# A two-layer attention and expert kernel on eight cores: a norm moved into the attention stage, two weight slots loaded ahead, wider first loads, and other banks and orders

**Trace summary.** One profiled execution on the slowest core, in us unless ns is written; L12 is line 12 of the kernel. 1 busy time (PEld: TensorE's weight loads), 2 busy tenths in 40 slices (PEclk: granted clock), 3 DMA queues, 4 the chain that ended last, 5 costly groups with the idle time before them and its releaser, 6 DMA issues. The chain is left out here.

```text
span 599.6 us, 10023 instructions; the slowest of 8 cores (590.7 to 599.6 us)
## 1 busy us (share of the span) xinstructions
PE 518.1 (86%) x3300; PEld 461.2 (77%) x3300; DVE 380.3 (63%) x1038; ACT 308.4 (51%) x780; POOL 246.0 (41%) x307
## 2 busy tenths in 40 slices
PE   1476899999999999999889847789999995889995
PEld 1455888889888898898778737789999994467773
DVE  4574778566686876868765534545797665456541
ACT  2365667585685886857755402236543431124551
POOL 1107279253395765957541122222232322214450
PEclk9999899999999999999999985979999998889987
DMA  3762100200202002010010115997876730000000
GB/s 106 193 138 70 36 1 1 87 3 1 89 2 79 11 1 88 2 37 1 2 35 1 36 39 174 205 253 273 270 257 231 241 97 1 0 2 1 1 2 14
DMA packets 24379, 46.19 MB, mean 77 GB/s; under 512 B 3465, under 2 KB 17169, under 8 KB 24329
## 3 DMA queue, kind: packets, MB, share of 16 engines
q1 hardware_dynamic: 24329, 45.56, 25.8%
HBM read 45.34 MB, written 0.22 MB: 76 GB/s over the span
## 5 line engine op out<-in xcount | busy, mean ns | idle before, releaser
L1630 PE MATMUL e_psU<-e_xt,e_w_raw 128*128 128x212 f32 x448 | 93.8, 356 | 5.1 <-DVE e_gf L1772 5.1
L1630 PEld LDWEIGHTS e_psU<-e_xt,e_w_raw 128*128 128x128 f32 x448 | 81.4, 198 | 6.4 <-DVE e_gf L1772 5.0
L1847 POOL TENSOR_TENSOR e_gl<-e_gf,e_gh 128x212 fp32r<-128x212 f32 x56 | 36.7, 656 | 101.7 <-ACT e_gh L1710 101.7
L701 ACT ACTIVATE l_pth<-l_psP 128x480 fp32r<-128x480 f32 (+2 forms) x104 | 50.6, 535 | 42.4 <-PE l_psP L555 42.3
L693 ACT ACTIVATE l_pr<-l_pr,l_nm 120x964 f32<-120x964 f32 (+4 forms) x56 | 56.0, 1001 | 26.6 <-DVE l_nm L848 26.3
L854 DVE TENSOR_TENSOR l_ptl<-l_psP,l_pth 128x480 fp32r<-128x480 f32 (+2 forms) x104 | 59.6, 611 | 5.5 <-ACT l_pth L701 5.4
L848 DVE CUSTOM_DVE_ANT_0 l_pr<-l_psS,g_mask 120x964 f32<-120x964 f32 (+3 forms) x48 | 55.2, 1149 | 5.7 <-PE l_psS L67 5.6
L65 PE MATMUL l_psO<-l_pth,l_vh 128*128 128x240 f32 (+1 forms) x192 | 56.5, 294 | 1.9 <-DVE l_ptl L854 1.9
L65 PE MATMUL l_psS<-l_kh,l_qh 128*120 128x512 f32 (+4 forms) x104 | 42.9, 413 | 15.4 <-DVE l_nm L848 12.5
L65 PE MATMUL l_psJ<-l_wh,l_xh 128*128 128x256 f32 (+2 forms) x148 | 50.7, 343 | 5.0 <-ACT l_vraw L661 4.2
L67 PE MATMUL l_psO<-l_pth,l_vl 128*128 128x240 f32 (+1 forms) x192 | 53.1, 277 | 0.0
(11 more groups left out here) (249 smaller groups left out, 1378.3 us busy)
## 6 DMA issues: line engine op xcount, KB each, us to landing
e_w_raw<-in_w_experts SPq DMA_DIRECT2D x28, 768.0 KB, 5.0
c_w_raw<-in_w_experts SPq DMA_DIRECT2D x8, 384.0 KB, 5.4
c_raw<-in_w_qkv_c SPq DMA_DIRECT2D x8, 328.0 KB, 5.2
l_wraw<-in_w_qkv_b SPq DMA_DIRECT2D x4, 512.0 KB, 6.5
l_woraw<-in_w_o_b SPq DMA_DIRECT2D x4, 512.0 KB, 4.2
l_wraw<-in_w_qkv_a SPq DMA_DIRECT2D x4, 512.0 KB, 5.1
l_woraw<-in_w_o_a SPq DMA_DIRECT2D x4, 512.0 KB, 3.6
c_lr<-in_lora SPq DMA_DIRECT2D x3, 448.0 KB, 16.6
```

The costliest lines, as they stand in the source:

```text
L701: act.activation(split_probs(pth, s, b), bank_of(s, b), ACT.Copy).then_inc(pt_hi, 1)
L1630: mm = pe.matmul(psU[n % NU][:, j * NS:(j + 1) * NS], W.raw[:, i % W.ring, c:c + P], xt[:, k, :], start=k == 0, stop=k == KT - 1)
L1847: pool.tensor_tensor(gl[:, n % G4, :], gf[:, n % G4, :], gh[:, n % G4, :].bitcast(F32), ALU.subtract).then_inc(g_lo, 1)
```

**Old kernel.**

- measured time, median of three runs: 602.2 us (600.0 to 602.22)
- profiled execution, its span (slowest core): 599.6 us (cores: 590.7 to 599.6)
- PE busy: 518.1 us (86%)
- DVE / ACT / POOL busy: 380.3 / 308.4 / 246.0 us
- attentions of layer 0: 0 to 353 us
- experts of layer 0: 353 to 507 us
- layer 1: 507 to 599.6 us

**Computes.**

```python
x = L0_attn_x                                   # (1, 1024, 256)
xn = _layernorm(x)
s = _L0_attn_ref(xn, ...)                       # 16 heads, 4 KV heads, D = 128, norm of q and k, RoPE, causal
g = _silu(_L0_ffn_ref(xn, ...))                 # a block of its own:
    # h = rmsnorm(x, ln_w); attention (16/4 heads, RoPE, causal); x2 = o @ wo + residual
    # h = rmsnorm(x2, ff_ln_w); logits = h @ gate_w; top 2 of 8 experts, softmax of the two
    # out = x2 + sum_e we[:, e] * ((silu(h @ w1[e]) * (h @ w3[e])) @ w2[e])        FF = 896
x = x + s * g
xn = _layernorm(x)
s = _L1_attn_ref(xn, ...)                       # window of 64 keys and 32 front keys
g = _silu(_L1_ffn_ref(xn, ...))                 # 8 experts, 256 wide, with low-rank adapters, top 2
x = x + s * g
```

**Patch.** In the first stage the loads of x's own rows take 128 rows where they can (122 before), x is normed in three batches instead of two, and the second part of the first weights is requested before the wait for x and split later. The norm of x2, its transposes and its copies move from the head of the expert stage into steps 36 to 39 of the attention stage (the second branch's x2 is complete after group 3; the groups of the other attention are running there). Two slots of expert weights, the norm's gains and the router's weights are loaded in that stage too; the expert stage adds two more slots to the same ring, and its router products move behind the first steps of the experts. The adapters are loaded at other places of the ring's order. In group 1 the first four products take three banks in turn. From step 50 on VectorE masks before its other work. In layer 1, products 1 and 2 have banks of their own, the router is cut into five pieces placed at five steps, gated rows have four buffers instead of two, both final projections stand behind the last tile, and the output is stored in three parts.

```diff
+    def more_slots(self, S, n):
+
+        raw = S.sb("w_more", [P, n, self.GB * self.BLOCK])
+        self.slots += [raw[:, j, :] for j in range(n)]
+        self.loaded += [S.sem(f"w_loaded{self.ring + j}") for j in range(n)]
+        self.ring += n
...
-    AT_START = {"PRODUCT": (-12, -11, -10, -9, -8, -7), "COPY": (-11, -10, -9, -8, -7, -7), "STAT": (-9, -7, -6, -5), "NORM": (-7, -6, -5, -4), "ROPE": (-6, -4, -3, -2), "TURN": (-5, -4, -2, -2), "SPLIT": (-3, -1, 0, 1)}
-    V_SPLIT, V_LOW, W_SPLIT = -2, -1, (-15, -13)
+    AT_START = {"PRODUCT": (-12, -11, -10, -9, -8, -7), "COPY": (-11, -10, -9, -8, -7, -6), "STAT": (-9, -7, -6, -5), "NORM": (-7, -6, -5, -4), "ROPE": (-8, -6, -5, -4), "TURN": (-7, -5, -4, -1), "SPLIT": (-5, -4, -3, 0)}
+    AT_SECOND = {"PRODUCT": {4: -7, 5: -6}, "COPY": {4: -6, 5: -5}}
+    V_SPLIT, V_LOW, W_SPLIT, W_AT_START, W_MOVED = -2, -1, (-15, -13), (-12, -11), {(1, 1): -4, (2, 1): 3}
+    ADD_ON_VECTOR = (0, 2)
+    AT_ONCE, LAST_IN_SCORES = 4, 2
     O_MUL, O_ADD = 11, 12
-    MASK_FIRST = (1, 6)
+    X2_STATS, X2_NORMED, X2_TURNED, X2_COPIED = 36, 37, 38, 39
...
+    MASK_FIRST, NO_PRODUCTS = (1, 6), TILES * (NGR - 1) - 6
...
-        x_batches = (range(0, 4), range(4, NX))
+        x_batches = (range(0, 4), range(4, NT), range(NT, NX))
+        x_loads = (1, 1, len(SLOTS))
...
+            return P if f + P <= NS else m
...
-            return (psJ, psS[:, 0:512], psS[:, 512:1024])[k % 3] if i == 0 else psJ
+            return (psJ, psS[:, 0:512], psS[:, 512:1024])[k % 3] if i == 0 or (i == 1 and k < AT_ONCE) else psJ
...
-                sp.dma_start(G["x"][0:n, t, :], a["xq"][o:o + n, :]).then_inc(x_in[1], 16)
-            sp.wait_ge(x_in[1], 16 * (1 + len(SLOTS)))
+                n = padded(o, n)
+                sp.dma_start(G["x"][0:n, t, :], a["xq"][o:o + n, :]).then_inc(x_in[2], 16)
             weights(0, 1)
+            sp.wait_ge(x_in[1], 16)
...
+                if i == HKV:
+                    for n, src in (("ff_lnw", "ff_ln_w"), ("gw", "gate_w0"), ("gw1", "gate_w1")):
+                        sp.dma_start(G[n][:], a[src]).then_inc(ff_in, 16)
+                    for j in range(G["W"].ring):
+                        G["W"].load(sp, j)
...
+            def turn_x2(t):
+
+                n, f = SLOTS[t][1], fill["x2", t, 0]
+                pe.wait_ge(x2_normed, t + 1)
+                wait_fill_used(pe, f - NPB)
+                for k in range(KT):
+                    mm = pe.transpose(psP[f % NPB][:, k * P:k * P + n], G["xn"][0:n, t, k * P:(k + 1) * P], G["ident"][0:n, 0:n])
+                mm.then_inc(filled, 1)
...
+            def x2_copy(t):
+
+                o_, n = SLOTS[t]
+                wait_filled(act, ("x2", t, 0))
+                act.wait_ge(ff_in, 16 * 3)
+                bank = psP[fill["x2", t, 0] % NPB]
+                for k in range(KT):
+                    x = act.activation(G["xt"][:, k, o_:o_ + n], bank[:, k * P:k * P + n], ACT.Copy, scale=G["ff_lnw"][:, k:k + 1])
+                x.then_inc(x2_copied, 1)
...
+            act.wait_ge(ident_in, 16)
+            act.activation(warm[:], G["ident"][:, 0:1], ACT.Copy)
             weights(0, 0)
             for t in x_batches[0]:
                 x_high(t)
-            weights(0, 1)
             for s in range(FIRST, END):
+                if s == X2_COPIED:
+                    for t in range(len(SLOTS)):
+                        x2_copy(t)
...
+                if s == W_AT_START[0]:
+                    weights(0, 1)
...
-                if i == 0:
+                if u in ADD_ON_VECTOR:
...
+            def x2_statistics():
+
+                dve.wait_ge(added, HKV)
+                for t, (_, n) in enumerate(SLOTS):
+                    dve.bn_stats(st2[0:n, t, :], G["x2"][0:n, t, :])
+                dve.drain()
+                for t, (_, n) in enumerate(SLOTS):
+                    dve.bn_aggr(mv2[0:n, t, :], st2[0:n, t, :])
+                dve.drain()
+                dve.tensor_tensor(rin2[:], mv2[:, :, 0], mv2[:, :, 0], ALU.mult)
+                dve.drain()
+                dve.scalar_tensor_tensor(rin2[:], rin2[:], EPS, mv2[:, :, 1], ALU.add, ALU.add).then_inc(x2_var, 1)
+
+            def x2_norm(t):
+                n = SLOTS[t][1]
+                dve.wait_ge(x2_rs, 1)
+                dve.tensor_scalar(G["xn"][0:n, t, :], G["x2"][0:n, t, :], rstd2[0:n, t:t + 1], None, ALU.mult).then_inc(x2_normed, 1)
...
+                if 0 <= s < S_ and mask_first(s):
                     masked(s)
...
+                        for t in (2 * k + 2, 2 * k + 3):
+                            if t < NX:
+                                x_low(t)
                         for t in (2 * k + 4, 2 * k + 5):
                             if t < NX:
                                 x_normed(t)
                         if k == 0:
                             mean_squares(1)
-                        for t in (2 * k + 2, 2 * k + 3):
-                            if t < NX:
-                                x_low(t)
+                        if k == 1:
+                            x_statistics(2)
+                        if k == 2:
+                            mean_squares(2)
...
+                if s == W_AT_START[1]:
+                    b_weights(0, 1)
...
-    UP_AT = (-6, -4, 0, 4, 8, 12, 16, 19)
-    GATE_AT = (-5, -3, 0, 5, 9, 13, 16, 19)
-    DOWN_AT = (-4, -2, 3, 6, 10, 14, 18, 22)
-    TAKE_AT = (-3, -1, 3, 7, 11, 14, 20, 23)
+    UP_AT = (-6, -4, 0, 4, 8, 12, 16, 21)
+    GATE_AT = (-5, -3, 0, 5, 9, 13, 16, 21)
+    DOWN_AT = (-2, 7, 9, 11, 13, 15, 19, 24)
+    TAKE_AT = (3, 7, 9, 11, 13, 16, 20, 25)
+    GF = 4
     rounds = [("k", 0), ("k", 1)] + [(g, t) for g in range(HKV) for t in range(2)]
     ROUND_AT = [-8, -7, -6, -4, 3, 6, 10, 14, 18, 21]
     TURN_AT = [-6, -5, -4, -2, 5, 10, 12, 17, 20, 24]
+    AHEAD = {1: 0, 2: 1}
     round_at = {s: r for r, s in enumerate(ROUND_AT)}
     turn_at = {s: r for r, s in enumerate(TURN_AT)}
-    VALUES_AT, LOGITS, SHIFT, ROUTE = -4, -8, -7, -6
-    FIRST = -10
+    VALUES_AT, LOGITS, SHIFT, ROUTE = -4, -6, -5, (-4, -2, -1, 0, 1)
+    FIRST = -8
+    SECOND_BANK = NHALF - 2
+    STORES = (((0, ROWS), (ROWS, SLOTS[0][1])), ((0, SLOTS[1][1]),))
...
+        def round_bank(r):
+
+            return psS[AHEAD[r]] if r in AHEAD else psJ
+
+        def half_bank(h):
+
+            return psJ if h == SECOND_BANK else psO
...
-                    pe.wait_ge(halves, r)
+                elif r not in AHEAD:
+                    pe.wait_ge(halves, r if r > 3 else 1)
                 for k in range(KT):
-                    mm = pe.matmul(psJ[0:n, 0:GW], xf[:, k, o:o + n], C["raw"][:, k, CHUNKS[c]], start=k == 0, stop=k == KT - 1)
+                    mm = pe.matmul(round_bank(r)[0:n, 0:GW], xf[:, k, o:o + n], C["raw"][:, k, CHUNKS[c]], start=k == 0, stop=k == KT - 1)
...
-                if s - LAG - 2 == last_of[NHALF - 2]:
-                    project(0)
+            project(0)
             project(1)
...
-                if e >= 2:
-                    dve.wait_ge(down_s, e - 1)
+                if e >= GF:
+                    dve.wait_ge(down_s, e - GF + 1)
                 dve.wait_ge(th1, e + 1)
-                dve.scalar_tensor_tensor(gf[:, e % 2, :], th[:], 0.5, psU[:, NS:2 * NS], ALU.mult, ALU.mult).then_inc(mul_s, 1)
+                dve.scalar_tensor_tensor(gf[:, e % GF, :], th[:], 0.5, psU[:, NS:2 * NS], ALU.mult, ALU.mult).then_inc(mul_s, 1)
...
-                if s == LOGITS:
+                if s == SHIFT:
                     dve.wait_ge(logits, 1)
                     for t, (_, n) in enumerate(SLOTS):
-                        dve.tensor_copy(G["logits"][0:n, t, :], psU[0:n, t * E:(t + 1) * E])
+                        dve.tensor_copy(G["logits"][0:n, t, :], psY[0:n, t * E:(t + 1) * E])
                     dve.drain()
                     shift_logits(dve, G, R, shifted)
-                if s == ROUTE:
+                if s == ROUTE[0]:
                     dve.wait_ge(powers, 1)
-                    top_of_softmax(dve, G, R)
+                    softmax_of_logits(dve, R)
+                if s == ROUTE[1]:
+                    top_two(dve, R)
+                if s == ROUTE[2]:
+                    shares_of_softmax(dve, R)
+                if s in ROUTE[3:5]:
+                    hot_experts(dve, R, ROUTE.index(s) - 3)
+                if s == ROUTE[4]:
+                    dve.drain()
+                    dve.tensor_tensor(G["we"][:], R["hot"][:, 0, :, :], R["hot"][:, 1, :, :], ALU.add)
...
-    TOP, EXP, SHARES, EXPERTS = 2, 3, 4, 5
-    HIGH, LOW, FOLD, ADD = 13, 20, 24, 25
-    acc = G["x2"]
+    LOGITS, TOP, EXP, SHARES, EXPERTS, GAINS = 2, 4, 5, 6, 7, 5
+    CLEAR, HIGH, LOW, FOLD, ADD = 1, 21, 24, 28, 29
+    ADAPTERS_AT, BLOCKS_AT = (5, 6, 8), (1, 2, 3, 4, 7, 9, 10, 11)
+    PIECES_AT = 12
+    acc, xt, W = G["x2"], G["xt"], G["W"]
     with Scope(nc, "e0") as S:
-        W = ExpertWeights(S, a["w_experts0"], 4)
```

(108 more changed lines are left out.)

119 lines of the change are left out of this document (65 added, 54 removed).

**Estimate beforehand.** The prediction took TensorE to be full in the steady parts, leaving holes at the start and around the stage changes. Its terms, 6 + 12.5 - 2 + 5 + 3 = 24.5 us, led from 602.2 to about 577 us, range 566 to 590.

**After the run.** Faster: a run takes 4.7% less time than it did.

The changed kernel takes 573.67 us, where the kernel before takes 602.21 us in the same comparison: a ratio of 0.9526, with a 95% interval from 0.9494 to 0.9558. That is 28.5 us less. The forecast was 577 us.

The account below looks back on a forecast made before the run.

Parts of the forecast that it names:

- The start: Start of the kernel: TensorE's 12.38 us wait for the next normed tile shrinks, worth 6 us.
- The step from the trace: Second batch of x at the start: tile ready near 16 us instead of 22.6, as the weight split comes later.
- The change to the experts: Last attention sum to first expert matmul: of 14 us only about 1.5 us of barrier stay, 12.5 us less.
- The moved norm: Attention stage: the work moved into it costs about 2 us.
- The hole in the expert stage: Early expert stage: about 8 us of hole, of which preloaded slots and later adapters give back 5 us.
- Layer 1: First 13 us of layer 1, PE busy 7.64 us: spare banks and the split router worth about 3 us.
- The strongest opposing case: Attention and expert stages: moved norm stalls in-order engines, reordered loads starve experts longer, 606 us; chance of slower 0.03.
- the forecast's ground against it: Attention stage: DMA is nearly idle through most of it, so ending slower at 606 us is unlikely.
- the 24 us: Whole kernel: the forecast gain, summed as 24.5 us, which the slower outcome would lose again.

**Why the forecast held, and which of its terms were mis-sized.**

The forecast was 577 us, with a range from 566 to 590 us; 573.7 us were measured. The direction and the place of most of the gain were right: it comes from holes at the start, at the change of stage to the experts, and in layer 1. The main cause of the 28.5 us is the sum of three stretches of the traces (means of the eight cores): the first mask of layer 0 (VectorE's masking of the first tile of scores) comes 10.9 us earlier, the gap before the first expert matmul shrinks from 14.1 to 1.1 us, and layer 1 from its first product on takes 6.6 us less. The expert stage gives another 2.6 us. Against that stand 3.8 us more in the attention stage. About a quarter of the gain isn't idle time: TensorE is busy for 509.5 instead of 516.7 us, with the same 3,300 matmuls, at a granted clock that is higher in the expert stage (0.990 instead of 0.965) and in layer 1. The forecast had no term for that. Three terms of the sum were mis-sized and one failed in its reason. That the total came so near is in part luck: the start, the change of stage and layer 1 gave some 9 us more than was forecast, the attention and expert stages together some 4 us less.

**The start was forecast at 6 us; it gave 10.9 us.** The step from the trace, that the second batch of x is turned near 16 us instead of 22.6 us, held: it was turned at 16.1 us on the slowest core, and on the mean of the cores at 15.4 instead of 20.7 us. The term counted only this wait. It left out that group 1's products, which share this stretch, used one bank and waited 4.2 us for ScalarE's copies out of it. With one bank for group 1 put back alone, the first mask came 4.9 us later; with the loads of 122 rows put back alone, 1.7 us later; with the whole start put back, 9.7 us later. These singles overlap with the order of the waits and are not a clean sum; the order of the waits wasn't tried alone. The mark itself moves by more than a microsecond: with the same old start it came at 52.6 us in one kernel and at 51.2 us in another.

**The change to the experts was forecast at 12.5 us; it gave 13.0 us.** The size was right, but the gap had three parts, which the forecast didn't tell apart, and it didn't name the first. With only the memset of the adapter buffer cut into pieces and the adapters loaded later, in the kernel before, the gap fell from 14.1 to 8.5 us. So 5.6 us of it had nothing to do with where the norm stands: a scaling on VectorE took 6.1 us beside GpSimd's memset of 6.07 us, and two of them took 0.61 us without it. The Trainium skill, on its page "SBUF — State Buffer", section "SBUF: two separate sides", says that VectorE in a two-port mode and GpSimd lock a shared pair of ports for a whole instruction, and the loser waits; the trace agrees, as the memset began first, at 356.70 us, and the scaling ended with it, near 362.8 us. Moving the norm brought another 2.4 us (a gap of 6.1 us in the changed kernel without the preloaded slots), and the preloaded slots the last 5.0 us (a gap of 1.1 us). The 2.4 us are a lower bound for the norm, as without preloading TensorE waits 5.9 to 7.7 us for the first transfer, whatever the norm does.

**The moved norm was forecast to cost 2 us in the attention stage; the stage grew by 3.8 us.** The term for the norm itself was about right: from last mask to last mask, the seven tiles of steps 35 to 41, in which it now stands, went from 37.7 to 40.2 us. What the term left out are the preloaded slots and the new order of masks. Steps 21 to 27 went from 37.6 to 39.2 us. With the preloading alone taken out they took 37.7 us again, so it cost about 1.6 us: in the changed kernel the two slots stand ahead of the next group's weights in the DMA queue, and ScalarE waited 2.17 us for these on one core. VectorE masks first from step 43 on, not from step 50. The tiles of steps 42 to 48 gained 0.9 us, the last seven lost 1.6 us (28.7 to 30.3 us), and from the last mask to the last sum it took 0.8 us more. So the new order shows no gain in these numbers. It wasn't tried alone. The first six steps took 1.5 us less.

**The hole in the expert stage was forecast to shrink by 5 us through preloaded slots and later adapters; this step failed in its reason, and the stage gave 2.6 us.** With the adapters later and the memset in pieces alone, the expert stage took 137.8 us, as long as before (137.7 us). The hole moved along with the adapters: in the changed kernel 10 us from 390 us on hold 38 matmuls where the 10 us before hold 67, and the clock fell to 0.83. What makes the hole are the adapters' three transfers themselves, 448 KB each into 16 partitions. While they run, the DMA engines are busy nearly all the time and move mostly 86 to 148 GB/s, where they reach 400 GB/s without them, and the weights behind them in the same ring of four slots come late. With only one row of each transferred, ScalarE's waits for weights in this stage summed to 2.8 us, against 10.1 to 15.5 us in three kernels of the same chip with whole adapters (means of four cores), TensorE's waits for gated rows to 0.4 us against 1.8 to 5.0 us, and the stage took 136.1 us against 138.7 to 141.3 us. The Trainium skill's page "SBUF — State Buffer", section "Door 1: The DMA port swizzle", says that a transfer's rate depends on how many of 16 ports its partitions reach, four partitions in a row to a port, and gives 435 GB/s for all 16. An estimate from that page for 16 partitions, four ports, is 109 GB/s. The trace agrees with it: in the changed kernel the longest run of slow slots has 110, 86, 119, 114, 104, 133, 148, 116 and 134 GB/s, with some of the weights among them. That the ports are the reason wasn't isolated; the adapters' rows are also shorter than the weights' (3.5 KB against 6 KB in a partition), and neither was changed alone. Of the 2.6 us that the stage did win, 2.2 us are shorter busy time of TensorE (129.0 to 126.8 us, at a mean granted clock of 0.965 and then 0.990), and its idle time hardly changed (8.7 and 8.3 us). Most of this clock is won in the first 10 us: before, 41 matmuls at a granted clock of 0.69; now 51 at clock 1.00. That the shorter gap ahead is the reason for the higher clock is argued from these windows and wasn't isolated.

**Layer 1 was forecast at 3 us; it gave 6.6 us by the landmarks** (7.6 us when the old layer 1 was put back alone into the changed kernel, a ratio of 0.9722 to the kernel before instead of 0.9526). The forecast named no row for its 3 us; TensorE's list of waits before has 1.9 us for the product bank and 1.5 us for gated rows. With one bank put back alone the head, from the first product to the first mask, took 22.6 us instead of 18.3 us, while the wait in TensorE's list was 2.9 us. So 4.3 us come from the two further banks. That the rest is the chain of product, rotation on VectorE and next product, of which the list shows only the wait, is argued. Of the 6.3 us in the head the rest, some 2 us, belongs to the router, the buffers and the tables together. Behind the head the changes cancel: 3.1 us more up to the last mask, 3.4 us less after it.

**The strongest opposing case**, that the moved norm stalls the attention stage and the reordered loads starve the experts for longer until 606 us result, was half seen. The attention stage did grow, by 3.8 us, and the forecast's ground against it, that DMA is nearly idle through most of that stage, didn't help where the preloaded slots stood ahead of the next weights. The experts were not starved for longer: the hole moved and kept its size. Both together were far too small to cancel the 24 us.

**What to carry to other kernels.**

At a change of stage, list everything that must be done before the first matmul, as several chains that end together: here a norm, a weight transfer of 4 to 5 us and an unrelated memset. Taking one away shows little until the next one goes too, and a memset beside the norm on VectorE can be the longest of them. Where a small transfer starves a stage, look at the GB/s in the slots in which it runs: here, moving it to another place in the queue moved the hole with it. Another layout over the partitions suggests itself and wasn't tried. Loads put ahead into a stage whose DMA engines are mostly idle still have a price where they stand in the queue before something that is needed soon: 1.6 us here, against 5.0 us gained. A bank that a matmul and its reader share can cost more than the wait that TensorE's list shows (4.3 us against 2.9 us in layer 1), or just as much (4.9 us against 5.0 us at the start). And where holes close, look at the busy time too: a quarter of this gain is the same matmuls at a higher granted clock.

**What the runs showed of the hardware that was not expected.**

- A GpSimd memset of 6.07 us held up a 122x256 scaling on VectorE from its usual 0.3 us to 6.1 us. In the changed kernel the memsets of 80x896 in pieces (1.62 us for two) still stretch VectorE operations beside them now and then: a cast of 128x16 elements took 1.67 us at 361.1 us, beside such a pair, where the same operation takes 0.17 us in layer 1.
- With three transfers of 448 KB into 16 partitions each among the weights, the DMA engines were busy for 99.9% of the time from 375 to 400 us at a mean of 202 GB/s, while the same ring without them ran in bursts of over 400 GB/s. From issue to landing the three took 14.6 us on the median, and weight groups of 768 KB beside them 10.1 and 12.3 us (medians of the two buffers), against 4.3 and 4.2 us without them (one core of each kernel).
- The granted clock of the first 10 us of the expert stage depended on the gap ahead of it, but not in steps with its length. Behind 14.1 us in which TensorE was busy for 3.4 us it was 0.70 to 0.82 on the eight cores, behind 8.5 us with as much work 0.70 to 0.77, and behind an idle 6 to 8 us 0.62 to 0.83. Behind an idle 1.9 us it was 1.00 on six cores and 0.83 on two.
